# A scan whose beta comes for one half of the batch by broadcast DMA, with a reordered step, two parts buffers and other load orders

## The chip, the cores and the metric

The kernel runs on one core of a Trainium2 chip. The metric is the device time of one execution in microseconds; less is better. TensorE multiplies matrices, VectorE and ScalarE work element by element, GpSimd does light element work, and SyncE issues most DMAs.

## The reference

The input x is (32, 512, 256) in float32. Four layers are added to it in turn: recurrent attention, a routed feed-forward, causal attention of 16 heads, and the same feed-forward again. The change touches the first most:

```python
xp = silu(einsum('btd,ed->bte', layernorm(x), W_in))
k, v, q = (proj(W) for W in (W_k, W_v, W_q))     # 8 heads of 32
beta = sigmoid(proj(W_beta) + b_beta)
def step(S, inp):                                 # 512 steps in series; S is (32, 8, 32, 32)
    k, v, q, beta = inp
    kn = k / (norm(k) + 1e-06)
    delta = v - einsum('bhij,bhj->bhi', S, kn)
    S = tanh(beta[..., None] * S + delta[..., None] * kn[..., None, :])
    Sq = einsum('bhij,bhj->bhi', S, q)
    return S, Sq * silu(Sq)
x = x + out @ W_out.T
```

The feed-forward is a light network on every token, and a heavy one on 256 tokens of each batch row that a score picks.

## The kernel before, in words

The stages run one after the other, with a barrier between them: project_phase (layernorm, xp, k, v, q, beta), scan_phase, light_phase and router and heavy_phase of the first feed-forward, the q/k/v stage, attention, and the second feed-forward. Results pass from stage to stage through DRAM.

**Projections.** 32 tiles (8 groups of 4 batch rows by 4 blocks of 128 steps) go through TensorE, VectorE and ScalarE, software pipelined. For v and beta, ScalarE and VectorE split the float32 tile vb into three bf16 parts in one buffer, `parts` (first_part L720, first_rest L630, second_part, last_part). SP stores them as v rows and beta rows (`vR`, `bR`), and L720 of the next tile waits for `vb_stored`. SP's list loads the weights before x.

**Scan.** The 32 batch rows are two halves, u = 0 and 1 (four z each; the states of one half are 128 partitions by 1024). In a step each half does the following:

1. spread_beta (L216, TensorE): two bf16 products of 0/1 matrices with the rows of beta write beta, repeated over the columns, to PSUM `acc`.
2. product (L297, VectorE): acc = acc * state. It waits for spread_beta.
3. retrieve (TensorE): v rows spread (L223), then minus state times kn (L226, `kz`) onto them, in PSUM `ret`.
4. delta (L299, VectorE): `dm` is ret times a mask.
5. outer (L244, TensorE): adds the outer product of dm and k (`kr`) to acc.
6. tanh (L312, ScalarE): state <- acc, into the other of two state buffers.
7. readout (L234, TensorE, `qz`) into PSUM `sq`, and copy_out (L316, ScalarE) to `qo`.

TensorE's list holds the two halves against each other; of its order in step t these lines are the core:

```python
spread_beta(1, t, e, k)
outer(0, t, e, k)
retrieve(1, t, par, e, k)
readout(1, t, par, ...)
spread_beta(0, t + 1, e2, k2)
outer(1, t, e, k)
retrieve(0, t + 1, 1 - par, e2, k2)
readout(0, t + 1, 1 - par, ...)
```

VectorE's list is product and delta of half 0, then of half 1. The operands come in blocks of 8 steps, double buffered. GpSimd's `expand` makes the masked block-diagonal forms of the next block out of chunks of 32 steps: four pairs of kz (L192) and qz (L194), then eight kr (L198). SP issues 5 row loads a block (load_rows L115, L118), 8 stores of the outputs (L123), and every fourth block 6 chunk loads (L107, L108, L110). 64 blocks make the 512 steps; loops hold 8 blocks.

**q/k/v.** 32 tiles: TensorE turns the normalised rows, ScalarE copies them to the one `xlT` (L1720), and then come the products for queries, keys (L1660) and values. Queries and keys are split in parts and stored by SP (12 DMAs a tile), as are the values (L1611); x is loaded two tiles ahead (L1607).

## Time and profile before

| | us |
|---|---|
| median of three runs (7648.86 to 7656.02) | 7655.68 |
| the profiled execution's own time | 7662.13 |
| its span in the trace | 7660.4 |
| projections | 0 to 783 |
| scan, its opening included | 783 to 3400 (steps from 833) |
| first feed-forward, light stage and router | 3400 to 3945 |
| its heavy stage | 3945 to 4437 |
| q/k/v | 4437 to 4905 |
| attention | 4905 to 6725 |
| second feed-forward | 6725 to 7660 |

Over the span TensorE is busy 88%, its weight loads 48%, VectorE 61%, ScalarE 50%, GpSimd 38%; the mean granted TensorE clock is 0.944 of full speed. The DMAs move 653.47 MB in 1238752 packets. Engines overlap, so the shares don't add up, and a share over the whole span mixes stages with different limits; the stage table is what to go by.

### The profile page before, as it was taken

How to read it: one execution, taken by the hardware profiler on the slowest of the kernel's cores; microseconds unless marked ns; L12 is line 12 of the kernel's file. 1: busy time of each engine (PE TensorE's matmuls, PEld its weight loads, DVE VectorE, ACT ScalarE, POOL GpSimd, SP SyncE). 2: the span in 40 equal slices, each digit the busy share in tenths (PEclk: the TensorE clock that was granted, in tenths of full speed). 3: DMA queues.
4: the chain of work that ended last, by engine and by line, in shares of the span. 5: the costliest groups of instructions: out<-in, count | busy, mean ns of one | idle time of the engine just before them, and what ended most of it. 6: DMA issues, size and time to landing. Idle time of an engine off the chain costs nothing. (4 is left out here: it accounts for less than half of the span.)

```text
span 7660.4 us, 158862 instructions
## 1 busy us (share of the span) xinstructions
PE 6777.0 (88%) x56168; PEld 3698.8 (48%) x56168; DVE 4670.2 (61%) x7496; ACT 3835.0 (50%) x6068; POOL 2945.7 (38%) x2820
## 2 busy tenths in 40 slices
PE   8888699999999999989549978899999999973699
PEld 4444355555555555547336645333333333342466
DVE  6666566666666666658541146677777777765311
ACT  4555355555555555556522134466666666644211
POOL 0000677777777777741114300122222222220243
PEclk9999899999999999999769999899999999986799
DMA  4554443333432334227311146433333333252111
GB/s 134 165 156 155 69 60 44 46 45 41 62 46 40 45 46 55 36 43 217 110 35 58 49 149 207 134 87 84 83 88 82 85 84 83 75 186 83 43 58 44
DMA packets 1238752, 653.47 MB, mean 85 GB/s; under 512 B 650422, under 2 KB 1213116, under 8 KB 1238332
## 3 DMA queue, kind: packets, MB, share of 16 engines
q1 hardware_dynamic: 1219900, 597.26, 32.9%
q0 software_dynamic: 18432, 50.36, 2.1%
q8 instruction: 295, 4.83, 0.3%
q14 instruction: 125, 1.02, 0.1%
HBM read 360.34 MB, written 285.51 MB: 84 GB/s over the span
## 5 line engine op out<-in xcount | busy, mean ns | idle before, releaser
L312 ACT ACTIVATE state<-acc 128x1024 f32<-128x1024 f32 x1024 | 1048.8, 1024 | 1020.1 <-PE acc L244 1020.1
L297 DVE TENSOR_TENSOR acc<-acc,state 128x1024 f32<-128x1024 f32 x1024 | 1262.5, 1233 | 481.9 <-PE acc L216 462.0
L1994 DVE TENSOR_REDUCE atmx<-atqp 128x2 f32<-128x1024 f32 x1024 | 1252.6, 1224 | 404.1 <-PE atqp L1913 350.5
L2048 ACT ACTIVATE atal<-atkp 128x512 f32<-128x512 f32 x2048 | 1114.1, 599 | 681.3 <-PE atkp L1922 679.9
L244 PE MATMUL acc<-dm,kr 64*128 64x256 f32 x8192 | 1131.0, 392 | 17.7 <-issue 15.8
L192 POOL TENSOR_SCALAR kz<-kbuf,negq 128x512 f32<-128x512 f32 x256 | 655.8, 2562 | 638.9 <-PE acc L244 625.2
L244 PEld LDWEIGHTS acc<-dm,kr 64*128 64x128 f32 x8192 | 786.5, 187 | 88.6 <-issue 19.3
L1892 POOL TENSOR_SCALAR_AFFINE_SELECT atlow<-atal 128x512 f32<-128x512 f32 x512 | 324.8, 634 | 1214.1 <-ACT atal L2048 1214.1
L198 POOL TENSOR_SCALAR kr<-krow,rowaq 128x512 f32<-128x512 f32 x512 | 790.9, 1582 | 0.0
L1922 PE MATMUL atkp<-atqk 99*128 99x512 bf16 x2048 | 692.6, 387 | 53.5 <-DMA atqk<-atrow 3.7
L299 DVE TENSOR_TENSOR dm<-ret,colm 128x256 f32<-128x256 f32 x1024 | 435.1, 425 | 424.0 <-PE ret L226 424.0
L1913 PE MATMUL atqp<-atqk 96*128 96x512 bf16 x2048 | 619.6, 384 | 24.4 <-DMA atqk<-qk_dram 20.5
L234 PE MATMUL sq<-state,qz 128*32 128x256 f32 x8208 | 623.9, 381 | 0.5 <-ACT state L312 0.5
L226 PE MATMUL ret<-state,kz 128*32 128x256 f32 x8192 | 622.6, 381 | 0.0
L194 POOL TENSOR_SCALAR qz<-qbuf,headq 128x512 f32<-128x512 f32 x256 | 525.0, 2051 | 0.0
L216 PE MATMUL acc<-rows,spread_b 64*128 64x512 bf16 x2048 | 401.9, 389 | 134.4 <-POOL kr L198 71.6
L316 ACT COPY qo<-sq 128x256 f32<-128x256 f32 x1026 | 382.2, 373 | 177.2 <-PE sq L234 79.1
L216 PEld LDWEIGHTS acc<-rows,spread_b 64*128 64x128 bf16 x2048 | 98.5, 93 | 626.7 <-ACT state L312 510.5
L1934 PE MATMUL atpo<-atal,atone 128*32 128x512 f32 (+3 forms) x4096 | 382.3, 445 | 1.2 <-ACT atal L2048 1.0
L1922 PEld LDWEIGHTS atkp<-atqk 99*128 99x128 bf16 x2048 | 156.4, 96 | 467.6 <-ACT atal L2048 356.8
L234 PEld LDWEIGHTS sq<-state,qz 128*32 128x32 f32 x8208 | 247.1, 110 | 199.6 <-issue 3.6
L561 PE MATMUL p_vb<-w_vb,xp 128*128 128x512 f32 x512 | 268.6, 674 | 73.9 <-ACT vb L748 73.9
(356 smaller groups left out, 9607.9 us busy)
## 6 DMA issues: line engine op xcount, KB each, us to landing
qk_dram<-prparts SPq DMA_DIRECT2D x384, 128.0 KB
atqk<-qk_dram SPq DMA_DIRECT2D x256, 192.0 KB, 3.0
atqk<-qk_dram SPq DMA_DIRECT2D x256, 128.0 KB, 2.8
v_rows_dram<-parts SPq DMA_DIRECT2D x32, 768.0 KB, 4.2
b_rows_dram<-parts SPq DMA_DIRECT2D x32, 768.0 KB, 6.5
rows<-v_rows_dram SPq DMA_DIRECT2D x64, 384.0 KB
rows<-b_rows_dram SPq DMA_DIRECT2D x256, 96.0 KB
xt<-in_L_attn_a_x_dram SPq DMA_DIRECT2D x32, 512.0 KB, 6.2
```

Source lines behind the costliest of these rows:

```text
L192: nc.gpsimd.tensor_scalar(kz[:, e, :, :, q::4], kbuf[:, r, :, at].rearrange("p (g c) t -> p t g c", c=8), negq[:, q:q + 1], None, ALU.mult ...
L194: nc.gpsimd.tensor_scalar(qz[:, e, :, :, 8 * q:8 * q + 8], qbuf[:, r, :, at].rearrange("p (g c) t -> p t g c", c=8), headq[:, q:q + 1], No ...
L198: nc.gpsimd.tensor_scalar(kr[:, e, :, :, a, 32 * q:32 * q + 32], krow[:, r, at], rowaq[:, a, q:q + 1], None, ALU.mult).then_inc(expanded, 1)
L226: mm = nc.tensor.matmul(ret[32 * z:32 * z + 32, u, 0:256], kz[:, e, k, 4 * u + z], state[:, par, u, 256 * z:256 * z + 256], start=False, s ...
L234: mm = nc.tensor.matmul(sq[32 * z:32 * z + 32, u, 0:256], weights(4 * u + z), state[:, par, u, 256 * z:256 * z + 256], start=True, stop=Tr ...
L244: mm = nc.tensor.matmul(acc[:, u, 256 * z:256 * z + 256], kr[64 * w:64 * w + 64, e, k, u, a], dm[64 * w:64 * w + 64, u], start=False, stop ...
L297: nc.vector.tensor_tensor(acc[:, u], acc[:, u], state[:, par, u], ALU.mult).then_inc(scaled_ready[u], 1)
L312: nc.scalar.activation(state[:, 1 - par, u], acc[:, u], ACT.Tanh).then_inc(state_ready[u], 1)
L1913: mm = nc.tensor.matmul(qp[:, c % 2, s], qk[0:R3, r, 0, h, qb * P:qb * P + P], qk[0:R3, r, 1, h, :], start=True, stop=True)
L1922: nc.tensor.matmul(kp[:, w % 2], qk[0:R3 + 3, r, 1, h, kb * P:kb * P + P], qk[0:R3 + 3, r, 0, h, :], start=True, stop=True).then_inc(k_don ...
L1994: nc.vector.tensor_reduce(mx[:, e, 0, 2 * c:2 * c + 2], qp[:, c % 2], AX_X, ALU.max, negate=True).then_inc(mx_done, 1)
L2048: nc.scalar.activation(al[:, s, h], kp[:, w % 2], ACT.Exp).then_inc(ex_done, 1)
```

## The change

**Scan.** Half 0 has no spread_beta any more. The projections store its beta in float32 (`bF`), and the scan loads it, one row of 4 KB sent to 32 partitions, with 4 DMAs for every 4 steps (load_beta) issued from GpSimd's list behind `expand`; `beta0` is double buffered. The product of half 0 is acc = beta0 * state. spread_values, the v products split off from retrieve, stand ahead of outer(1) for half 0 and behind readout(0) for half 1. `kr` is loaded by 16 small DMAs a block in place of GpSimd's eight instructions on krow, and the first block's kz and qz are made by VectorE. `rows` is split in two, k and q chunks come in quarters, and SP waits for the last outer product of a block rather than its last retrieve.

**Projections.** `parts` has two buffers with a semaphore each; beta parts are stored for half 1 alone, and a store of plain beta for half 0, for which put_b waits. Two x loads stand ahead of the weights. **Light stages.** The loads of x and of the scan's outputs (cell) for the first tiles stand ahead of the constants. **q/k/v.** Two xlT buffers; the turn of the next tile stands between queries and keys; x loads stand ahead of the weights and are three tiles ahead; VectorE's and ScalarE's lists are reordered to match.

The core of the diff, with 8 columns of indentation left out:

```diff
-krow = sb("krow", [P, 2, TC, 2, 32])
...
-rows = sb("rows", [P, 2, TS, 2, 512], BF16)
+rows_v = sb("rows_v", [P, 2, TS, 256], BF16)
+rows_vb = sb("rows_vb", [P, 2, TS, 512], BF16)
+beta0 = sb("beta0", [P, 2, 4, 1024])
...
+EX = 8
+CONSTS = 18
+LOADS = 8 * 16
+ROWLOADS, STORES, BETALOADS = 22 * 16, 8 * 16, 4 * 16
...
-    def load_chunk(c, r):
-        now, part, at = bass.ds(c * TC, TC), bass.ds(c // (P // TC), 1), bass.ds(c % (P // TC) * TC, TC)
-        sp.dma_start(kbuf[:, r], kT[part, :, :, at].rearrange("o p g t -> p (o g) t")).then_inc(loaded[r], 16)
-        sp.dma_start(qbuf[:, r], qT[part, :, :, at].rearrange("o p g t -> p (o g) t")).then_inc(loaded[r], 16)
-        for z in range(4):
...
+    def load_chunk(c, r, quarters):
+        part, at = bass.ds(c // (P // TC), 1), bass.ds(c % (P // TC) * TC, TC)
+        for j in quarters:
+            g = slice(16 * j, 16 * j + 16)
+            sp.dma_start(kbuf[:, r, g], kT[part, :, g, at].rearrange("o p g t -> p (o g) t")).then_inc(loaded[r], 16)
+            sp.dma_start(qbuf[:, r, g], qT[part, :, g, at].rearrange("o p g t -> p (o g) t")).then_inc(loaded[r], 16)
     def load_rows(m, e):
         now = bass.ds(m * TS, TS)
-        sp.dma_start(rows[12:60, e, :, :, 0:256], vR[now].rearrange("t u z k c -> (z k) (t u) c")).then_inc(rows_loaded[e], 16)
+        for u, dst in enumerate((rows_v, rows_vb)):
+            sp.dma_start(dst[12:60, e, :, 0:256], vR[now, u].rearrange("t z k c -> (z k) t c")).then_inc(rows_loaded[e], 16)
         for w in (0, 1):
             for h in (0, 1):
-                sp.dma_start(rows[64 * w:64 * w + 12, e, :, :, 256 * h:256 * h + 256].rearrange("k t u c -> k (t u) c"),
-                             bR[now, :, 2 * w + h].rearrange("t u k c -> k (t u) c")).then_inc(rows_loaded[e], 16)
+                sp.dma_start(rows_vb[64 * w:64 * w + 12, e, :, 256 * h:256 * h + 256],
+                             bR[now, 2 * w + h].rearrange("t k c -> k t c")).then_inc(rows_loaded[e], 16)
+        for z in range(4):
+            for q in range(4):
+                sp.dma_start(kr[32 * z + q:32 * z + 32:4, e, :, :, z % 2, 32 * q:32 * q + 32].rearrange("c t u j -> c (t u) j"),
+                             kN[now].rearrange("t (u z) (c q j) -> z q c (t u) j", u=2, q=4, j=32)[z, q]).then_inc(rows_loaded[e], 16)
...
-        sp.wait_ge(ret_ready[1], m * TS + TS)
+    def block_ahead(m, e, rows_ahead, chunk):
+        sp.wait_ge(outer_ready[1], m * TS + TS + AHEAD)
         if rows_ahead:
             load_rows(m + 2, e)
...
+    def piece(n, k):
+        c = k // 4 + (2 if k % 4 >= 2 else 1)
+        return n * 2 + c, c % 2, [(k + 2) % 4]
...
     with sp.Fori(0, NS // 8 - 1) as n:
         for k in range(8):
-            after(n * 8 + k, k % 2, True, (n * 2 + 2 + k // 4, k // 4) if k % 4 == 2 else None)
+            block_ahead(n * 8 + k, k % 2, True, piece(n, k))
...
+    def load_beta(m, r):
+        now = bass.ds(m * TS + 4 * r, 4)
+        for q in range(4):
+            nc.gpsimd.dma_start(beta0[32 * q:32 * q + 32, r], bF[now, q].rearrange("t z c -> t (z c)").partition_broadcast(32)
+                         ).then_inc(beta_loaded[r], 16)
+    for r in (0, 1):
+        load_beta(0, r)
...
-        for a in (0, 1):
-            for q in range(4):
-                nc.gpsimd.tensor_scalar(kr[:, e, :, :, a, 32 * q:32 * q + 32], krow[:, r, at],
-                                        rowaq[:, a, q:q + 1], None, ALU.mult).then_inc(expanded, 1)
-    with pool.Fori(0, NS // 8) as n:
+    def betas_ahead(m):
+        for r in (0, 1):
+            pool.wait_ge(scaled_ready[0], m * TS + 4 * r - 4)
+            pool.sem_inc(passed, 1)
+            load_beta(m, r)
...
             expand(n * 8 + k, k // 4, k, k % 2)
+            betas_ahead(n * 8 + k)
...
+    def spread_beta(t, e, k):
+        pe.wait_ge(state_ready[1], t + 1)
+        for w in (0, 1):
+            mm = nc.tensor.matmul(acc[:, 1, 512 * w:512 * w + 512], spread_b[64 * w:64 * w + 64], rows_vb[64 * w:64 * w + 64, e, k],
+                                  start=True, stop=False, skip_group_check=True)
+        mm.then_inc(beta_ready, 1)
+    def open_acc():
+        for w in (0, 1):
+            mm = nc.tensor.matmul(acc[:, 0, 512 * w:512 * w + 512], spread_b[64 * w:64 * w + 64], rows_vb[64 * w:64 * w + 64, 0, 0],
+                                  start=True, stop=False, skip_group_check=True)
+        mm.then_inc(acc_opened, 1)
+    def spread_values(u, e, k):
+        for z in range(4):
+            nc.tensor.matmul(ret[32 * z:32 * z + 32, u, 0:256], spread_v[:, 32 * z:32 * z + 32], rows[u][:, e, k, 0:256],
+                             start=True, stop=False, skip_group_check=True)
+    def retrieve(u, t, par, e, k):
         pe.wait_ge(state_ready[u], t + 1)
-        for w in (0, 1):
-            mm = nc.tensor.matmul(acc[:, u, 512 * w:512 * w + 512], spread_b[64 * w:64 * w + 64], rows[64 * w:64 * w + 64, e, k, u],
-                                  start=True, stop=False, skip_group_check=True)
...
-                spread_beta(0, t + 1, e2, k2)
+                spread_values(0, e2, k2)
                 outer(1, t, e, k)
                 retrieve(0, t + 1, 1 - par, e2, k2)
                 readout(0, t + 1, 1 - par, lambda g: qz[:, e, k, g])
+                spread_values(1, e2, k2)
...
-    def step(t, par):
-        for u in (0, 1):
-            dve.wait_ge(beta_ready[u], t + 1)
...
+        nc.vector.tensor_scalar(kz[:, 0, :, :, q::4], kbuf[:, 0, :, 0:TS].rearrange("p (g c) t -> p t g c", c=8),
+                                negq[:, q:q + 1], None, ALU.mult).then_inc(expanded, 1)
+        nc.vector.tensor_scalar(qz[:, 0, :, :, 8 * q:8 * q + 8], qbuf[:, 0, :, 0:TS].rearrange("p (g c) t -> p t g c", c=8),
+                                headq[:, q:q + 1], None, ALU.mult).then_inc(expanded, 1)
+    dve.wait_ge(acc_opened, 1)
+    def delta(u, t):
+        dve.wait_ge(ret_ready[u], t + 1)
+        nc.vector.tensor_tensor(dm[:, u].rearrange("p (c i) -> p c i", i=N), ret[:, u, 0:256].rearrange("p (c i) -> p c i", i=N),
+                                colm[:].unsqueeze(2).to_broadcast([P, 8, N]), ALU.mult).then_inc(delta_ready[u], 1)
+    def step(m, k, t, par):
+        if k % 4 == 0:
+            dve.wait_ge(beta_loaded[k // 4], m * BETALOADS + BETALOADS)
+        dve.wait_ge(state_ready[0], t + 1)
+        nc.vector.tensor_tensor(acc[:, 0], beta0[:, k // 4, k % 4], state[:, par, 0], ALU.mult).then_inc(scaled_ready[0], 1)
+        delta(0, t)
+        dve.wait_ge(beta_ready, t + 1)
+        nc.vector.tensor_tensor(acc[:, 1], acc[:, 1], state[:, par, 1], ALU.mult).then_inc(scaled_ready[1], 1)
+        delta(1, t)
     with dve.Fori(0, NS // LOOP) as n:
         for s in range(LOOP * TS):
-            step(n * LOOP * TS + s, s % 2)
+            step(n * LOOP + s // TS, s % TS, n * LOOP * TS + s, s % 2)
...
+    def store_beta(B, tt, u):
+        if u:
+            sp.sem_inc(b_stored, 16)
+        else:
+            sp.wait_ge(b_sig, B * 4 + tt + 1)
+            sp.sem_inc(passed, 1)
+            sp.dma_start(bF[tt * P:tt * P + P, :, bass.ds(B, 1)].rearrange("t q o c -> t q (o c)"),
+                         vb[:, :, 1].rearrange("p q b c -> p q (b c)")).then_inc(b_stored, 16)
...
+        part = parts[:, tt % 2].rearrange("p s (q x c) -> p (s q) x c", q=4, x=2)
+        at = vR[tt * P:tt * P + P, u, bass.ds(B - 4 * u, 1)]
+        sp.dma_start(at.rearrange("t z k c -> t (z k) c"), part[:, :, 0]).then_inc(vb_stored[tt % 2], 16)
+        if u:
+            at = bR[tt * P:tt * P + P, bass.ds(B - 4, 1)]
+            sp.dma_start(at.rearrange("t z k c -> t (z k) c"), part[:, :, 1]).then_inc(vb_stored[tt % 2], 16)
+        else:
+            sp.sem_inc(vb_stored[tt % 2], 16)
...
+        if valid(m, b - 1):
+            store_beta(*before, u)
+            store_k(*before)
...
+    step(-1, 1, 0)
+    step(-1, 2, 0)
     loads(sp)
...
+            wait(dve, b_stored, n * 16)
...
-def steps(eng, step):
-    for j in range(-3, 4):
+def steps(eng, step, begun=0):
...
+        load_x(0, 0)
+        step(-1, 1)
+        with nc.allow_non_contiguous_dma(reason="small constants"):
+            sp.dma_start(w1_raw[:], w1.rearrange("(k p) m -> p k m", p=P)).then_inc(w_loaded, 16)
...
+            load_cell(0, 2)
+        steps(sp, step, 2)
...
-    with sp.Fori(0, NB // 2 - 1) as m:
+    for x, src in enumerate((Wq, Wk, Wv)):
+        sp.dma_start(w[:, x], src.rearrange("(k p) m -> p k m", p=P)).then_inc(w_loaded, 16)
+    load(2, 0)
+    with sp.Fori(0, NB // 2 - 2) as m:
         for e in (0, 1):
-            load(m * 2 + e + 2, e)
+            load(m * 2 + e + 3, 1 - e)
             store(m * 2 + e, e)
...
+    def tile(n, e, turn_ahead):
+        pe.wait_ge(xlT_done, done(n, 1))
+        queries_or_keys(n, e, 0)
+        if turn_ahead:
+            turn(n + 1)
+        queries_or_keys(n, e, 1)
+        values(n, e)
...
+        nc.scalar.copy(xlT[:, e], pa[:]).then_inc(xlT_done, 1)
+    def tile(n, e, m, turn_ahead, deviations_ahead):
         act.wait_ge(qk_stored[e], done(m, 0, 12 * 16))
-        for x in (0, 1):
-            act.wait_ge(qk_done, done(n, x + 1, 2))
-            nc.scalar.copy(parts[:, e, x, 0], pqk[:, x]).then_inc(p1, 1)
-        for x in (0, 1):
-            act.wait_ge(rest1, done(n, x + 1, 2))
-            nc.scalar.copy(parts[:, e, x, 1], rest[:, x]).then_inc(p2, 1)
+        act.wait_ge(qk_done, done(n, 1, 2))
+        nc.scalar.copy(parts[:, e, 0, 0], pqk[:, 0]).then_inc(p1, 1)
+        if turn_ahead:
+            put_turned(n + 1, 1 - e)
+        act.wait_ge(rest1, done(n, 1, 2))
+        nc.scalar.copy(parts[:, e, 0, 1], rest[:, 0]).then_inc(p2, 1)
+        if deviations_ahead:
+            deviations(n + 2, e)
```

## Rows read from the trace of the kernel before

**Rows 1.** Windows: length, PE, PEld, DVE, ACT, POOL busy (count), clock, DMA share, GB/s.
```profile
833.00:3400.00 2567.00, 2485.73 (x30736) 1380.86 (x30736) 1696.93 (x2048) 1430.65 (x2050) 1897.35 (x1008) 0.99 0.33 45
```

**Rows 2.** Timeline of the scan: start us, us, engine, line, operation [idle before <-releaser].
```profile
2007.18 1.23 DVE L297 TENSOR_TENSOR acc<-acc,state 128x1024 f32<-128x1024 f32 x1 [0.39 <-PE acc L216]
...
2008.11 1.03 ACT L312 ACTIVATE state<-acc 128x1024 f32<-128x1024 f32 x1 [0.94 <-PE acc L244]
2008.12 0.61 PE L226 MATMUL ret<-state,kz 128*32 128x256 f32 x8
...
2008.81 0.42 DVE L299 TENSOR_TENSOR dm<-ret,colm 128x256 f32<-128x256 f32 x1 [0.39 <-PE ret L226]
...
2009.19 0.39 PE L216 MATMUL acc<-rows,spread_b 64*128 64x512 bf16 x2
...
2009.42 1.09 PE L244 MATMUL acc<-dm,kr 64*128 64x256 f32 x8
...
2010.44 0.29 PE L223 MATMUL ret<-rows,spread_v 128*32 128x256 bf16 x4
...
2010.55 1.02 ACT L312 ACTIVATE state<-acc 128x1024 f32<-128x1024 f32 x1 [0.94 <-PE acc L244]
```

**Rows 3.** Timeline of SP's queue in the scan: first load of two blocks.
```profile
1999.21 0.33 SPq L115 DMA_DIRECT2D rows<-v_rows_dram  x1
...
2038.21 0.33 SPq L115 DMA_DIRECT2D rows<-v_rows_dram  x1
```

**Rows 4.** Projections: timeline of p_k products; waits of L720 (us, times).
```profile
54.43 3.62 PE L553 MATMUL p_k<-w_k,xp 128*128 128x256 f32 x16
...
73.36 3.62 PE L553 MATMUL p_k<-w_k,xp 128*128 128x256 f32 x16
...
94.04 3.62 PE L553 MATMUL p_k<-w_k,xp 128*128 128x256 f32 x16
...
738.03 3.62 PE L553 MATMUL p_k<-w_k,xp 128*128 128x256 f32 x16
...
  DMA b_rows_dram<-parts: 152.9, 31
```

**Rows 5.** Timeline of the q/k/v stage, TensorE and SP's queue.
```profile
4608.47 0.39 SPq L1611 DMA_DIRECT2D v_dram<-prvout  x1
...
4609.32 3.70 PE L1660 MATMUL prpqk<-prxlT,prwq 128*128 128x512 f32 x8 [1.30 <-ACT prxlT L1720]
...
4619.85 0.40 SPq L1607 DMA_DIRECT2D prxt<-x_dram  x1
...
4622.07 3.69 PE L1660 MATMUL prpqk<-prxlT,prwq 128*128 128x512 f32 x8 [1.30 <-ACT prxlT L1720]
```

**Rows 6.** Timeline of attention, and durations of L2012 over the span.
```profile
6711.74 0.63 POOL L1892 TENSOR_SCALAR_AFFINE_SELECT atlow<-atal 128x512 f32<-128x512 f32 x1 [2.67 <-ACT atal L2048]
6711.87 0.78 DVE L2012 TENSOR_TENSOR atxt<-atxt,aton 128x256 f32<-128x256 f32 x1
...
L2012 DVE TENSOR_TENSOR atxt<-atxt,aton x128: 424/425/780, 4932.2 to 6721.2; 128x256 f32<-128x256 f32 x128
```

**Rows 7.** Timeline of GpSimd's expansion in the scan.
```profile
2005.84 2.57 POOL L192 TENSOR_SCALAR kz<-kbuf,negq 128x512 f32<-128x512 f32 x1 [8.90 <-PE acc L244]
...
2010.29 2.58 POOL L192 TENSOR_SCALAR kz<-kbuf,negq 128x512 f32<-128x512 f32 x1
...
2023.62 12.34 POOL L198 TENSOR_SCALAR kr<-krow,rowaq 128x512 f32<-128x512 f32 x8
```

**Rows 8.** Two windows (columns as rows 1), GpSimd's DMA issues, issue to landing.
```profile
6729.00:6730.50 1.50, 0.00 (x0) 0.00 (x0) 0.00 (x0) 0.00 (x0) 0.00 (x0) 0.50 0.26 74
3948.50:3950.50 2.00, 0.00 (x0) 0.00 (x0) 0.00 (x0) 0.00 (x0) 1.39 (x3) 0.50 1.00 401
...
3951.42 0.95 POOL L1451 DMA_INDIRECT haxg<-xr_dram,haidx  x1 [0.30 <-issue]
...
x_dram<-hares,haidx POOLq DMA_INDIRECT x64, 2.4
```

More of the change, by code:

```diff
@@ L91, in scan_phase @@
         rows_loaded = [sem(f"s_rows{e}") for e in (0, 1)]
+        beta_loaded = [sem(f"s_bload{r}") for r in (0, 1)]
         stored = [sem(f"s_stored{e}") for e in (0, 1)]
@@ L468, in _ @@
         def _(sp):
-            loads(sp)
-            with nc.allow_non_contiguous_dma(reason="rows of 128 bytes"):
-                for f in range(2):
-                    src = b_beta.rearrange("(f q) i -> f q i", f=2)[f]
-                    sp.dma_start(bias[:, :, f], src.partition_broadcast(P)).then_inc(bias_loaded, 16)
             def load(B, tt):
@@ L513, in step @@
                 if valid(m, b - 1):
-                    store_parts(*before)
+                    store_parts(*before, u)
                 if valid(m, b):
                     store_q(m, b)
-            steps(sp, step)
-            for s in (k_stored, q_stored, kn_stored, vb_stored):
-                sp.wait_ge(s, (32 if s is vb_stored else 16) * TILES)
+            step(-1, 1, 0)
+            step(-1, 2, 0)
+            loads(sp)
+            with nc.allow_non_contiguous_dma(reason="rows of 128 bytes"):
+                for f in range(2):
+                    src = b_beta.rearrange("(f q) i -> f q i", f=2)[f]
+                    sp.dma_start(bias[:, :, f], src.partition_broadcast(P)).then_inc(bias_loaded, 16)
+            for j in range(-1, 4):
+                step(j // 4, j % 4, 0)
+            with sp.Fori(1, 4) as m:
+                for b in range(4):
+                    step(m, b, 0)
+            for b in range(4):
+                step(4, b, int(b > 0))
+            with sp.Fori(5, TILES // 4 - 1) as m:
+                for b in range(4):
+                    step(m, b, 1)
+            for j in range(TILES - 4, TILES + 1):
+                step(j // 4, j % 4, 1)
+            for s in (k_stored, q_stored, kn_stored, b_stored, *vb_stored):
+                sp.wait_ge(s, 16 * TILES)
         @block.gpsimd
@@ L870, in valid @@
             return not isinstance(m, int) or 0 <= m * 4 + b < NB
-        def steps(eng, step):
-            for j in range(-3, 4):
+        def steps(eng, step, begun=0):
+            for j in range(begun - 3, 4):
                 step(j // 4, j % 4)
@@ L1664, in tile @@
                     for k in range(2):
-                        mm = nc.tensor.matmul(pv[:, t], xlT[:, k, t * P:t * P + P], w[:, 2, k], start=(k == 0), stop=(k == 1))
+                        mm = nc.tensor.matmul(pv[:, t], xlT[:, e, k, t * P:t * P + P], w[:, 2, k], start=(k == 0), stop=(k == 1))
                 mm.then_inc(v_done, 1)
-                next_row()
-            tiles(pe, turn, tile)
+            def tile(n, e, turn_ahead):
[5 more added lines that the diff above has]
+                values(n, e)
+            turn(0)
+            with pe.Fori(0, NB // 2 - 1) as m:
+                for e in (0, 1):
+                    tile(m * 2 + e, e, True)
+            tile(NB - 2, 0, True)
+            tile(NB - 1, 1, False)
         @block.vector
@@ L1694, in tile @@
             def tile(n, e, m, next_row):
-                next_row()
                 for x in (0, 1):
@@ L1732, in tile @@
                 nc.scalar.copy(vout[:], pv[:]).then_inc(v_put, 1)
-            tiles(act, deviations, tile)
+            deviations(0, 0)
+            put_turned(0, 0, reused=False)
+            deviations(1, 1)
+            with act.Fori(0, NB // 2 - 1) as m:
+                for e in (0, 1):
+                    tile(m * 2 + e, e, m, True, True)
+            tile(NB - 2, 0, NB // 2 - 1, True, False)
+            tile(NB - 1, 1, NB // 2 - 1, False, False)
 def attention_phase(nc, tag, xin, qk_parts, v_rows, xout):
```

182 lines of the change are left out of this document (89 added, 93 removed).

## The prediction, made before the changed kernel ran

> **What bounds the kernel now.** The stages run one after another with a barrier between, so a gain in one is a gain in the whole. The change touches the projections (0 to 783 us), the scan's opening (to 833), the scan (833 to 3400), the openings of the two light stages, and the q/k/v stage (4437 to 4905). I read the busy times by stage first: the scan is a third of the time, and TensorE is in use for 2486 of its 2567 us [rows 1]. Then came the timelines of scan, projections and q/k/v, then the queues and the DMA rates.
>
> In the scan TensorE is busy, yet what times it is a ring [rows 2]. The tanh of one half starts at 2008.11 and lets that half's beta spread start at 2009.19, 1.08 us on. The outer products of the other half stand behind the spread in TensorE's list and start 0.23 later (2009.42). Their tanh starts 1.13 after them (2010.55). 1.08+0.23+1.13 = 2.44 us per half, 4.88 a step. A block of 8 steps takes 39.0 us by SP's loads (1999.21 to 2038.21) [rows 3]. 64 blocks are 2496 of the 2567 us; the other 71, loop turns and the like, the change leaves.
>
> In the projections one tile follows the other after 18.9 and 20.7 us, and then, over the 28 intervals from 94.04 to 738.03, after 23.0 us [rows 4]. What comes in is ScalarE's cast L720, which waits 31 times, 152.9 us in all, for the store of the one parts buffer [rows 4]. In q/k/v a tile takes 12.75 us (4609.32 to 4622.07), and TensorE idles 1.30 of it until the turned rows are copied, which starts only after the turn [rows 5].
>
> **The change part by part.**
>
> *Projections.* The second parts buffer gives L720 its slot a tile earlier. What is late next is TensorE, at 18.9 us in the interval before that wait begins. I take 19.0: 28x4.0+1.7 = 114 us less. A new wait, for the beta store ahead of put_b, I cost at nothing: a quarter tile or more lies between issue and need; without that cover half of the tiles lose some us. Bounds 0 (another store takes the place) and 114. x loads ahead of the weights, and a shorter tail: 8 us less, by one cast wait of 4.9 (152.9/31) at the end and about as much for x; bounds 0 and 12.
>
> *q/k/v.* The turn and its copy move under the key product and the 1.30 goes: TensorE could do 11.45. But SP, from one v store to the end of the next x load (4608.47 to 4620.25), is issuing nearly all the time: 14 DMAs, 11.8 us, 0.8 each [rows 5]. SP is late next. 31x(12.75-11.8) = 29 us less, and 4 at the opening, where x no longer waits behind the weights. Bounds 0 and 45.
>
> *Scan opening.* GpSimd's expansion ahead of step 0, four pairs of 4.45 and eight kr of 1.54 (12.34/8) [rows 7], is 30 us. Eight VectorE instructions and row loads take its place, but 8 beta DMAs now share the engines with the k and q loads, and 22 small DMAs follow. I take half, 15 us less, bounds 0 and 30.
>
> *Light openings.* Nine DMAs now stand ahead of the constants, for which VectorE's preparation waits: at 0.8 each [rows 5] at most 7, I take 5 us more; bounds -3 and 8.
>
> *Scan, order.* Half 0 needs no beta spread, and the v products stand where nothing waits. Half 1 still spreads, outer(0) behind it, and the ring becomes: spread 0.23, outer(0) 1.02 (2009.42 to 2010.44), retrieve to delta 0.69 (2008.12 to 2008.81), delta 0.42, 0.06 to outer(1), outer(1) to tanh 1.13, tanh to spread 1.08 [rows 2]. That is 4.63 a step, 37.0 a block: 2.0x64 = 128 us less if nothing else moves in.
>
> *Scan, what moves in.* The product of half 0 was acc (PSUM) by state, 1.23 us [rows 2]. It is now beta0 by state, both in SBUF; I keep 1.23. But in two places of the trace VectorE's L2012, which has both inputs in SBUF, starts inside a GpSimd instruction that reads SBUF, and then takes 0.78 us for 0.42. One stands in [rows 6]: GpSimd 6711.74 to 6712.37, L2012 6711.87 to 6712.65, 0.28 behind GpSimd's end. I read that as waiting for GpSimd's whole instruction, with 0.14 of start-up hidden. In the scan a pair of GpSimd's kz and qz takes 4.45 us (2005.84 to 2010.29) [rows 7], four pairs a block, 17.8 us. During them a step holds one product and one pair in series: 1.09+4.45-0.14 = 5.40 us, or 5.68 with nothing hidden. Four such steps and four of 4.63 are 40.1 to 41.2; once the product has some 0.7 to spare (its delta waits for the retrieve anyhow), so 39.4 to 40.5. I take 40.3, near the unhidden end, since two short cases are thin: 1.3x64 = 83 us more, instead of 128 less. Bounds 37.0 and 41.2. The removed kr work frees GpSimd, which bound nothing.
>
> The Trainium skill, "SBUF — State Buffer", section "Who interferes with whom", says that a VectorE instruction with two SBUF inputs and a GpSimd instruction that reads SBUF share a read interface, and that the second to start fully blocks. By that rule the block is the 40 us above, without it 37.0; rows 6 agree with it.
>
> *Scan, the queues.* SP issues 22+2+8 DMAs a block where it issued 5+8 and now and then 6. At 0.8 [rows 5] this is 26 us of 40, hidden by buffers a block deep; the packets are much the same in number. GpSimd issues 8 DMAs of 512 KB a block, 1.25 us each if they are like its indirect ones (0.95 and 0.30 between) [rows 8]. Four of them stand behind the expansion, which starts a step and some 1.1 us into the block (5.7), takes 17.8 and about 3.8 of waiting, and ends near 27.3. Their betas are due at 40.0, so 12.7 us are free for 2.1 MB. At the best rate in the trace, 401 GB/s, they take 5.2 us; at that of one row of 1 KB sent to 128 partitions, 74 GB/s, they take 28 [rows 8]; 2.4 us to land, as GpSimd's scatters have [rows 8], come on top. I take the first kind, as these rows are of 4 KB; both ends stay.
>
> **Sum.** -114-8-29-4-15+5+83 = -82 us. The sum is made against the profiled run, 7662.1 (span 7660.4), 6.4 above the median: 7580 there, 7574 on the median; I say 7575.
>
> **Rivals.**
> *A, no lock.* The two-input product runs beside GpSimd as the old one did. For it: only two cases, each behind an instruction of 0.63 us. Against: both show it. 83+128 = 211 less: 7364.
> *B, betas late.* The load issued behind the expansion becomes the bound. For it: 74 GB/s in the one clean broadcast. Against: 401 GB/s elsewhere, and longer rows. Every us beyond 12.7 costs 64. From 14.0 us on (2.1 MB in 11.6, 181 GB/s) the kernel is slower than before. At 150 GB/s (14+2.4) the block is 44.0, +237, 7811; at 74 it is 58 and 8730.
> The Trainium skill, same page, section "Door 1: The DMA port swizzle", says that 32 partitions reach 8 of 16 ports and gives 189 GB/s at 1 MiB. By that these loads take an estimated 11.1 us and the landing, 0.8 too long, +51, 7625. No row here shows such a transfer.
> *C, the projections keep 23 us.* A store ring or put_b takes the place: 114 more, 7688. Against: the interval of 18.9 had stores too, though fewer.
> *D, the scan's block stays 39* by something I miss: 7491.
>
> **Numbers.** Forecast 0.48, A 0.20, B 0.20 (slower in three quarters of it), C 0.06 (slower), D 0.06. A measurement here can't tell less than 0.2%, 15 us, from no change. Faster: 0.48+0.20+0.05+0.06 = 0.79; slower 0.18; within 0.03, taken from B and C. The forecast's own range is 7510 to 7640. The range for 8 in 10 takes in A, D, C and the milder B: 7340 to 7705.
>
> **What the changed profile would show.** Projections: starts of the p_k products 19.0 apart, no wait of L720 for a store. q/k/v: 11.8 a tile, SP without a pause. Scan: products of half 0 that start late or last 2 to 3 us in four steps of each block, those steps 5.4 to 5.7 beside others of 4.6, blocks of 40.3. Products of 1.23 throughout and blocks of 37 would be A; VectorE waiting for the DMA of beta0 would be B. I am wrong, too, if the idle time of TensorE in the stretched steps brings its granted clock, 0.99 in the scan now [rows 1], down.

## The result: 7468.3 us, ratio 0.9765

The changed kernel takes 7468.34 us (median of three, 7462.56 to 7489.05) against 7655.68 before: ratio 0.9765, 95% interval 0.9734 to 0.9795, 187 us less. The forecast was 7575, 81 less, with a range of 7340 to 7705. The sign and the range held; the size did not. The profiled execution took 7462.56 us, with a span of 7460.9, so against the profiled one of before it gained 199.5.

The page of the changed kernel, busy time and DMA queues (packets, MB, share of 16 engines):

```profile
PE 6638.2 (89%) x55146; PEld 3663.8 (49%) x55146; DVE 4698.5 (63%) x7507; ACT 3834.5 (51%) x6068; POOL 2451.3 (33%) x2809
...
q1 hardware_dynamic: 1188668, 580.52, 31.6%
q0 software_dynamic: 92160, 318.82, 18.3%
```

The queue of GpSimd's transfers now moves 319 MB. Busy times by stage (columns as in [rows 1]): projections, scan, q/k/v.

```profile
0.00:655.00 655.00, 615.24 (x2068) 351.35 (x2068) 496.63 (x853) 386.47 (x450) 0.68 (x6) 0.99 0.56 175
...
705.00:3231.00 2526.00, 2394.88 (x29708) 1361.09 (x29700) 1717.32 (x2048) 1427.65 (x2050) 1425.12 (x1008) 0.99 0.77 147
...
4271.00:4711.00 440.00, 390.52 (x1313) 222.68 (x1313) 280.46 (x564) 198.84 (x226) 5.09 (x17) 0.93 0.62 200
```

In the scan the DMA share went from 0.33 to 0.77 and the clock stayed at 0.99 [rows 1]. Where the 199.5 us went, from the first and last start of one operation of each stage in both traces:

| | forecast | measured |
|---|---|---|
| projections, first to last p_k product | -114 | -116.4 (705.9 to 589.5) |
| x ahead of weights, tail, scan opening | -8 -15 | -12.4 (-1.1 and -11.3) |
| scan | +83 | -40.3 |
| opening of the first light stage | +5 | +4.8 |
| q/k/v, first statistics to first attention product | -33 | -28.2 (435.9 to 407.7) |
| all else | 0 | -7 |

One term is far off, by 123 us, and it is the scan.

**Projections.** The p_k products start 18.9 apart throughout, where [rows 4] had 23.0. Timeline of TensorE:

```profile
72.73 3.19 PE L637 MATMUL p_k<-w_k,xp 128*128 128x256 f32 x14
...
91.67 3.19 PE L637 MATMUL p_k<-w_k,xp 128*128 128x256 f32 x14
```

The cast that waited 152.9 us for the store, now L805, no longer waits for a DMA (us, times):

```profile
L805 ACT CAST parts<-vb x32: 1897/1900/1902, 54.4 to 639.6; 128x2048 bf16<-128x2048 f32 x32
...
  ACT vb L798: 5.8, 30
```

**The scan's step.** Its median is 4.711 us, against 4.875 before and 4.63 in my ring. Timeline of one:

```profile
2000.41 1.13 PE L281 MATMUL acc<-dm,kr 64*128 64x256 f32 x8
...
2001.59 1.02 ACT L368 ACTIVATE state<-acc 128x1024 f32<-128x1024 f32 x1 [0.94 <-PE acc L281]
...
2002.66 0.39 PE L242 MATMUL acc<-rows_vb,spread_b 64*128 64x512 bf16 x2
2002.89 1.03 PE L281 MATMUL acc<-dm,kr 64*128 64x256 f32 x8
...
2003.85 0.64 PE L263 MATMUL ret<-state,kz 128*32 128x256 f32 x8
...
2004.55 0.42 DVE L345 TENSOR_TENSOR dm<-ret,colm 128x256 f32<-128x256 f32 x1 [0.22 <-PE ret L263]
2004.73 0.29 PE L256 MATMUL ret<-rows_v,spread_v 128*32 128x256 bf16 x4
...
2005.02 1.23 DVE L352 TENSOR_TENSOR acc<-beta,state 128x1024 f32<-128x1024 f32 x1
2005.13 1.13 PE L281 MATMUL acc<-dm,kr 64*128 64x256 f32 x8
```

Outer(1) at 2000.41, its tanh 1.18 on, spread 1.07 on, outer(0) 0.23 on, retrieve 0.96, delta 0.70, outer(1) 0.58: 4.72. I had 0.48 for delta to outer(1) and got 0.58, because outer(1) follows the end of delta (2004.97) by 0.16 and not by 0.06; the tanh comes 1.17 behind outer(1) (median) and not 1.13; and the retrieve comes 0.96 behind outer(0) and not 1.02. 4.63+0.10+0.04-0.06 = 4.71. TensorE has almost nothing to wait for in that step any more.

**The hold.** GpSimd's kz (L207) and qz (L209), and the product of half 0 (L352), in one of the worst places:

```profile
1427.57 2.60 POOL L207 TENSOR_SCALAR kz<-kbuf,negq 128x512 f32<-128x512 f32 x1
1427.63 2.17 DVE L352 TENSOR_TENSOR acc<-beta,state 128x1024 f32<-128x1024 f32 x1
1430.02 2.05 POOL L209 TENSOR_SCALAR qz<-qbuf,headq 128x512 f32<-128x512 f32 x1
```

The product is held, as I forecast, but not until GpSimd's instruction ends. It ends 0.37 ahead of it, and its 0.94 too much ends some 1.0 us after L207 began. Over all 512 products the duration follows from the start alone: beginning 0.0 us into a GpSimd instruction 2.17, 0.4 in 1.8, 0.6 to 0.7 in 1.5 to 1.7, 0.8 in 1.4 (54 of them behind an L209), 0.9 to 1.0 in 1.23 to 1.37, and from 1.1 on 1.23, with both kinds of instruction. 81 products last over 1.3 us, by 21 us together. The Trainium skill, "SBUF — State Buffer", "Who interferes with whom", has the second of the two fully blocked for the whole instruction of the first. The trace agrees that the second is held, and not with the length: held until 1.0 to 1.1 us into the instruction, not until its end at 2.0 to 2.6.

**Stops and turns.** Something I had not priced is in the scan. TensorE stops in the middle of its eight outer products, with no semaphore between them:

```profile
1105.56 1.02 PE L281 MATMUL acc<-dm,kr 64*128 64x256 f32 x7
...
1107.85 0.48 PE L281 MATMUL acc<-dm,kr 64*128 64x256 f32 x1 [1.27 <-issue]
...
1108.36 1.02 ACT L368 ACTIVATE state<-acc 128x1024 f32<-128x1024 f32 x1 [2.71 <-PE acc L281]
```

And at each turn of the loop of 64 steps everything waits. Here are VectorE's first product of the next turn, TensorE's first product, and the stretch behind it (length, TensorE busy, granted clock, DMA share, GB/s):

```profile
1019.76 1.23 DVE L352 TENSOR_TENSOR acc<-beta,state 128x1024 f32<-128x1024 f32 x1 [8.39 <-issue]
```

```profile
1022.05 0.61 PE L242 MATMUL acc<-rows_vb,spread_b 64*128 64x512 bf16 x2 [8.29 <-issue]
...
1017.00:1027.00 10.00, 4.95 (x34) 0.50 0.82 135
```

The granted clock is 0.50 there, the lower of the two levels (1.2 GHz), and the eight outer products behind the turn took 1.92 and 1.49 us where they take 1.03 and 1.13. So a turn costs twice: TensorE idles 7.3 to 8.7 us, and behind it the lower clock stands for 6.8 to 10.2 us, in each of the seven turns.

I measured them in all traces alike: a turn is what the last step of a loop body takes over the median step; the stops are what all other steps take over it. Before: stops 9 us, turns 57, changed: stops 45, turns 65. What I call stops holds the slow first steps behind a turn too: 8 of the 9 before, and 7 of the 45 changed. The other 38 us lie in 31 steps, mostly at the same steps of the loop body (block 2 step 0 and block 3 step 1 in seven of the eight bodies, block 4 step 2 in five). Step 0.164x512 = 84 less, stops 36 more, turns 7 more: 41 less, against 40.3 measured.

### The profile page after: what moved, and what is told of

It reads as the page before. It is cut to its first block and busy times, and to the rows that moved or that the text cites. A ratio compares the mean times of both kernels' runs of the same rounds, so it can differ in the third digit from the quotient of the medians.

```text
span 7460.9 us, 160834 instructions
## 1 busy us (share of the span) xinstructions
PE 6638.2 (89%) x55146; PEld 3663.8 (49%) x55146; DVE 4698.5 (63%) x7507; ACT 3834.5 (51%) x6068; POOL 2451.3 (33%) x2809
## 5 line engine op out<-in xcount | busy, mean ns | idle before, releaser
L281 PEld LDWEIGHTS acc<-dm,kr 64*128 64x128 f32 x8192 | 769.6, 187 | 282.0 <-issue 246.0
L207 POOL TENSOR_SCALAR kz<-kbuf,negq 128x512 f32<-128x512 f32 x252 | 677.0, 2686 | 526.1 <-PE acc L281 519.3
L355 DVE TENSOR_TENSOR acc<-acc,state 128x1024 f32<-128x1024 f32 x512 | 631.2, 1233 | 254.2 <-PE acc L242 254.2
L352 DVE TENSOR_TENSOR acc<-beta,state 128x1024 f32<-128x1024 f32 x512 | 653.2, 1276 | 92.9 <-issue 59.2
L175 POOL DMA_DIRECT2D beta<-b_full_dram x512 | 279.3, 549 | 1226.3 <-POOLq L32 655.5
L263 PE MATMUL ret<-state,kz 128*32 128x256 f32 x8192 | 664.3, 393 | 3.1 <-issue 3.1
L271 PE MATMUL sq<-state,qz 128*32 128x256 f32 x8208 | 645.5, 381 | 8.8 <-issue 8.2
L209 POOL TENSOR_SCALAR qz<-qbuf,headq 128x512 f32<-128x512 f32 x252 | 515.5, 2046 | 0.0
L271 PEld LDWEIGHTS sq<-state,qz 128*32 128x32 f32 x8208 | 270.6, 111 | 188.4 <-issue 13.5
L263 PEld LDWEIGHTS ret<-state,kz 128*32 128x32 f32 x8192 | 162.9, 108 | 349.7 <-issue 349.6
L2032 PEld LDWEIGHTS atqp<-atqk 96*128 96x128 bf16 x2048 | 196.1, 98 | 193.7 <-issue 27.5
```

What stands on the lines that cost most here:

```text
L207: nc.gpsimd.tensor_scalar(kz[:, e, :, :, q::4], kbuf[:, r, :, at].rearrange("p (g c) t -> p t g c", c=8), negq[:, q:q + 1], None, ALU.mult ...
L209: nc.gpsimd.tensor_scalar(qz[:, e, :, :, 8 * q:8 * q + 8], qbuf[:, r, :, at].rearrange("p (g c) t -> p t g c", c=8), headq[:, q:q + 1], No ...
L263: mm = nc.tensor.matmul(ret[32 * z:32 * z + 32, u, 0:256], kz[:, e, k, 4 * u + z], state[:, par, u, 256 * z:256 * z + 256], start=False, s ...
L271: mm = nc.tensor.matmul(sq[32 * z:32 * z + 32, u, 0:256], weights(4 * u + z), state[:, par, u, 256 * z:256 * z + 256], start=True, stop=Tr ...
L281: mm = nc.tensor.matmul(acc[:, u, 256 * z:256 * z + 256], kr[64 * w:64 * w + 64, e, k, u, a], dm[64 * w:64 * w + 64, u], start=False, stop ...
L352: nc.vector.tensor_tensor(acc[:, 0], beta0[:, k // 4, k % 4], state[:, par, 0], ALU.mult).then_inc(scaled_ready[0], 1)
```

## The experiments

All were timed in 3 rounds (the last but one of the table in 5) beside the kernel before. The columns come from the starts of the tanh of half 0 in the profiled execution of each; the opening runs from the last p_k product to the first retrieve. prod_psum, beta_thin and thin_psum leave out the true beta of half 0.

| kernel | us | ratio, interval | step | stops | turns | opening |
|---|---|---|---|---|---|---|
| before | 7655.7 | | 4.875 | 9 | 57 | 92 |
| changed | 7468.3 | 0.9734 to 0.9795 | 4.711 | 45 | 65 | 81 |
| prod_psum | 7497.0 | 0.9775 to 0.9808 | 4.712 | 72 | 65 | 81 |
| beta_thin | 7376.5 | 0.9615 to 0.9647 | 4.712 | 8 | 28 | 69 |
| thin_psum | 7366.6 | 0.9616 to 0.9645 | 4.711 | 5 | 23 | 67 |
| v_in_place | 7621.4 | 0.9930 to 0.9964 | 4.875 | 100 | 94 | 81 |
| before_v_ahead | 7579.0 | 0.9877 to 0.9910 | 4.764 | 6 | 46 | 91 |
| both_spread | 7410.0 | 0.9662 to 0.9696 | 4.765 | 14 | 36 | 63 |
| both_spread_loop32 | 7373.2 | 0.9617 to 0.9652 | 4.765 | 3 | 4 | 62 |
| loop32 | 7435.3 | 0.9694 to 0.9729 | 4.711 | 71 | 8 | 82 |
| parts_single | 7543.6 | 0.9842 to 0.9877 | 4.711 | 53 | 64 | 90 |
| spread_and_traffic | 7884.0 | 1.0284 to 1.0316 | 4.765 | 363 | 144 | 82 |
| both_spread_unrolled | 7367.6 | 0.9614 to 0.9640 | 4.765 | 0 | none | 62 |
| traffic_3kb | 7494.4 | 0.9756 to 0.9829 | 4.765 | 57 | 59 | 77 |

**Does the hold cost time?**

```diff
-nc.vector.tensor_tensor(acc[:, 0], beta0[:, k // 4, k % 4], state[:, par, 0], ALU.mult)
+nc.vector.tensor_tensor(acc[:, 0], acc[:, 0], state[:, par, 0], ALU.mult)
```

> The product of half 0 reads its own half of acc in place of beta0, so it has one SBUF input and the numbers of half 0 are no longer the reference's; the beta transfers and all waits stay. Theory 1 (short hold: a product with two SBUF inputs is held only when it starts in the first 1.1 us or so of a GpSimd expansion instruction; 81 products of the changed kernel are over 1.3 us, 21 us too long together): every product 1.23 us, scan about 20 us shorter, 7450. Rival 2 (no such hold, the long products come from the beta transfers that write SBUF): the long products stay long, 7468. Rival 3 (the 4 steps of expansion are each stretched as I predicted): over 100 us shorter.

All 512 products take 1.23, so the hold is what it was taken for, and the beta transfers did not lengthen them. But the kernel got no faster; its stops were larger (with four waits of ScalarE for an output store, 20 us together), so the run does not decide on the cost. thin_psum makes the same edit where the traffic is gone:

> beta_thin with the product of half 0 reading acc in place of beta0, as in prod_psum: neither the hold nor the traffic is left (half 0 does not compute the reference). Theory (the hold lengthens products by up to 0.9 us but falls where the product has slack, so it costs under 5 us): 7376 as beta_thin, and the 29 us that prod_psum lost were traffic. Rival (the hold costs what the long products sum to, 12 us): 7364. Rival 3 (a product that is not held is worse, by what it does to GpSimd): over 7390.

7366.6 against 7376.5, the intervals one upon the other, the step 4.71 in both. The times alone would not show a cost under some 15 us, but the steps do: beta_thin's steps away from the turns have no excess over the median, though nearly all of its 64 held products (12 us together, none over 0.40) stand in them. The 7 us by which the scans of the two differ stand at the turns. Longer holds stand in the changed kernel itself. The two longest (2.17 us) lengthened their step by 0.16, the next two (2.03) by 0.02; together the holds cost it under 1 us. The reason is in its timeline: delta of half 0 waits 0.64 us for its retrieve anyhow, and outer(0), at 2002.89, comes 1.35 after the end of a product that began at 2000.31 and took 1.23. A hold of up to 0.6 is free, and the longest, 0.94, made its step 4.87.

**What do the transfers cost?**

```diff
-nc.gpsimd.dma_start(beta0[32 * q:32 * q + 32, r], bF[now, q].rearrange("t z c -> t (z c)").partition_broadcast(32))
+nc.gpsimd.dma_start(beta0[32 * q:32 * q + 32, r, :, 0:128], bF[now, q, 0, 0:128].partition_broadcast(32))
```

> Each beta DMA of the scan sends rows of 512 B to 32 partitions in place of 4 KB rows: same number of DMAs and of rows, an eighth of the bytes; the rest of beta0 is a constant, so half 0 does not compute the reference. Theory F (TensorE stops for 0.5 to 1.8 us at fixed places of its loop body, four a loop, because the load of its next instructions stands behind the beta transfers): these stops are gone or below 0.2 us, the scan is 25 to 35 us shorter, 7440. Rival (the stops are a wait for kr or rows, or a cost of the place in the code): they stay, 7468. If the beta transfers also delayed the loop turns (9.3 us each), those get shorter; I expect them unchanged.

92 us less than the changed kernel, three times what I expected. The stops went from 45 to 8 (all 8 right behind a turn), and the turns too, from 65 to 28, which I had thought a fixed cost; the opening lost 12. So the bytes of the transfers cost 75 us in the steps. The reverse run adds unused transfers to both_spread (described below):

> both_spread with the broadcast transfers added and used by nobody: GpSimd issues the same 8 DMAs a block (rows of 4 KB to 32 partitions, at nearly the same times, here out of kN) into one buffer; VectorE waits for their landing as in the changed kernel. Theory F (the transfers alone lengthen turns, make stops and lengthen the opening; who reads beta0 has no part in it): step 4.77, stops of 1 to 2 us in some steps 0 to 2 of a block (some 40 us together where both_spread had 12), turns of 9 us, 60 together where it had 36: about 55 more in the steps, perhaps 15 in the opening, 7465 to 7480. Rival (the stops come from the new product or its waits): 7410 as both_spread.

Far too much. Each set went out one step later than in the changed kernel, and met SP's loads of kr. Timeline of SP's queue, and the waits of ScalarE (us, times, longest):

```profile
1500.45 22.90 SPq L120 DMA_DIRECT2D kr<-kN_dram  x16
...
1524.36 10.18 SPq L109 DMA_DIRECT2D qbuf<-qT_dram  x1
```

```profile
ACT qo L362 <- DMA cell_dram<-qo: 388.7, 29, 17.0
```

SP's issues drag while the engines are full (22.9 us for the 16 loads of kr, where a like group of the changed kernel took 16.0), so its stores go out late and ScalarE waits for the buffer. What tells here is a new wait and not the old one, so I set the timing right:

> both_spread with broadcast transfers that nobody uses, now double buffered and issued after the same steps as the changed kernel's (spread_and_traffic had one buffer, so each set went out a step later, met the kr loads, and SP's stores came late); rows of 3 KB in place of 4, so three quarters of the bytes. Theory F: the transfers alone bring back about three quarters of what separates both_spread from the changed kernel beside the step itself: stops and turns 48 together become 80 to 90, the opening 63 becomes 75 to 80, step 4.77: 7450 to 7470. Rival (what spread_and_traffic lost is a late store or late landing, and the transfers in their right place are hidden): 7410 to 7420.

It took 84 us more than both_spread, more than the 40 to 60 expected: stops 14 to 57, turns 36 to 59, opening 63 to 77, with nobody reading what was loaded. But the stops are of three kinds here. 20 us belong to four waits of ScalarE for an output store, the wait that spoiled spread_and_traffic; 24 stand in the first two steps behind a turn (14 in both_spread); and 13 are stops of TensorE like those of the changed kernel, of which both_spread has none. So transfers that nobody reads do make such stops, and lengthen turns and opening; that they account for all 38 us of the changed kernel rests on beta_thin. Seen in the changed kernel, in the 5 us around the stop at 1106:

```profile
q1 hardware_dynamic: 866, 0.43, 60.1%
q0 software_dynamic: 149, 0.50, 48.9%
q8 instruction: 1, 0.02, 1.7%
```

A packet of instructions moves in that window, over engines that are taken up fully. It began at 1104.80, and TensorE went on at 1107.85. The packet records of the traces tie the two further: outside the turns, the changed kernel has 19 stops of TensorE over 0.4 us without a releaser, and each of them ends 2.6 to 3.7 us after a 16 KB instruction packet has begun, though such packets come 10 us apart on average. In prod_psum it is 17 of 17 (2.7 to 3.6), in v_in_place 39 of 39 (2.6 to 3.5), in loop32 23 of 23 (2.5 to 3.1), in traffic_3kb 5 of 5 (3.0 to 3.9). both_spread and beta_thin move as many of these packets (253 and 244) and have no such stop. That TensorE waits for just this packet is still a reading, as the trace doesn't say whose instructions it holds, but it is a close one: the stops have no other releaser, mostly keep their places in the code, and go with the traffic. The Trainium skill, "Runtime: NRT & Kernel Launch", "Instruction fetch mechanics", says that a sequencer fetches its code in blocks over a DMA queue of its own, that this is mostly hidden, and that a taken branch out of the two blocks held forces a fetch before work goes on. The traces agree on the branch (every turn costs) and on "mostly hidden" where traffic is light (no stops of TensorE outside the turns), and not with a DMA share of 0.77 (38 us).

**Which part makes the step shorter?** The v products back in retrieve, the rest as changed:

```diff
+                spread_values(u, e, k)        # in retrieve, behind the wait for the state
-                        spread_values(0, e2, k2)
-                        spread_values(1, e2, k2)
```

> The v products of both halves stand in retrieve again, behind the wait for the state; everything else is the changed kernel. Theory (VectorE's delta stands between retrieve and outer, so 0.29 us more ahead of kz delays delta, and TensorE idles for it): the step goes from 4.71 to 5.1 or 5.2, the scan is 200 to 240 us longer, 7690, slower than the kernel before. Rival (TensorE's list is full, and only the sum of its work counts): the step stays near 4.7, 7470.

Neither: 4.88. Timeline:

```profile
2005.88 1.09 PE L282 MATMUL acc<-dm,kr 64*128 64x256 f32 x8
...
2006.90 0.29 PE L256 MATMUL ret<-rows_vb,spread_v 128*32 128x256 bf16 x4
...
2007.03 0.60 PE L264 MATMUL ret<-state,kz 128*32 128x256 f32 x8
...
2008.28 1.13 PE L282 MATMUL acc<-dm,kr 64*128 64x256 f32 x8 [0.22 <-DVE dm L342]
```

Only the v product of half 1 is in the path, and from outer(0) to outer(1) it takes 2.40 in place of 2.24. The turns and stops were larger too (94 and 100); why isn't known. And the kernel before with the v products ahead of spread_beta(0), and behind readout(0):

> The kernel before with only one thing changed: the v products stand ahead of the beta spread of half 0 and behind the readout of half 0. Both betas are still spread by TensorE. Theory (what times the old step is tanh, spread, outer, tanh of the two halves in turn, and the v products lie in idle time of TensorE): step 4.88, block 39.0, 7655, no change. Rival (the new order is what gives the shorter step, beta0 or not): step 4.7 and 7570.

The step is 4.764, and 77 us are gone with this move alone (57 in the step, 11 in the turns). Timeline:

```profile
2003.86 1.03 PE L246 MATMUL acc<-dm,kr 64*128 64x256 f32 x8
...
2004.94 1.02 ACT L318 ACTIVATE state<-acc 128x1024 f32<-128x1024 f32 x1 [0.94 <-PE acc L246]
...
2006.02 0.39 PE L216 MATMUL acc<-rows,spread_b 64*128 64x512 bf16 x2
...
2006.24 1.03 PE L246 MATMUL acc<-dm,kr 64*128 64x256 f32 x8
```

The ring is the same as in [rows 2], but the eight outer products take 1.03 where they took 1.09, and their tanh follows 1.08 behind them in place of 1.13. Twice that difference is the 0.11 of the step. What stands behind them in TensorE's list is now kz and not v, but that is not what did it: outer(1) takes 1.13, with its tanh 1.17 behind, in the changed kernel, where kz follows, and just the same in v_in_place, where v follows. What goes with the duration is how far ahead the first weights of the eight are loaded (PEld is the weight load):

```profile
2003.63 0.39 PE L216 MATMUL acc<-rows,spread_b 64*128 64x512 bf16 x2
2003.71 0.78 PEld L246 LDWEIGHTS acc<-dm,kr 64*128 64x128 f32 x8
```

These weights are loaded 0.155 ahead of the products at 2003.86, and that is the median of all; before it is 0.070, and for outer(1) of the changed kernel, whose weights wait for delta, 0.031. With 0.155, 0.070 and 0.031 the eight take 1.03, 1.09 and 1.13, in all six traces compared (before, before_v_ahead, changed, v_in_place, both_spread, beta_thin). Ahead of the beta spread now stand the bf16 v products, where the float32 readout stood; why the weights come earlier behind them isn't shown. So the four kernels make a table: with v in its place the step is 4.875 with beta0 or without; with v ahead 4.764 without and 4.711 with it. The broadcast is worth 0.05 a step, some 28 us.

**Without the broadcast.** The changed kernel, with the beta rows of both halves spread by TensorE again:

```diff
-    nc.vector.tensor_tensor(acc[:, 0], beta0[:, k // 4, k % 4], state[:, par, 0], ALU.mult)
+    nc.vector.tensor_tensor(acc[:, 0], acc[:, 0], state[:, par, 0], ALU.mult)
...
                         spread_values(0, e2, k2)
+                        spread_beta(0, t + 1, e2, k2)
...
-                expand(n * 8 + k, k // 4, k, k % 2); betas_ahead(n * 8 + k)
+                expand(n * 8 + k, k // 4, k, k % 2)
```

> The changed kernel without its main part: the beta of half 0 goes as bf16 rows through TensorE's spread again (ahead of the outer products of half 1, behind the v products), its product reads acc, and the broadcast transfers and the store of plain beta are gone. Everything else of the change stays (v products ahead, kr by DMA, parts and xlT buffers, load orders). Theory (beta0 gives 4.76 to 4.71 a step, 25 us, and its transfers take back some 74 us by delaying TensorE's instruction loads): step 4.76, no stops over 5.5 inside a loop body, turns of 6 to 8 us, 7430, about 35 faster than the changed kernel. Rival (beta0 is what makes the scan faster, as the change's name says): 7490 or more.

7410.0, 58 below the changed kernel and 20 below what I expected; the intervals of their ratios lie apart. Step 28 us more, stops 31 and turns 29 less, opening 18 less: 50 of the 58. The opening is seen in SP's queue: with the first eight broadcasts under way, one q load takes 17.87 us to issue (changed kernel),

```profile
662.84 17.87 SPq L110 DMA_DIRECT2D qbuf<-qT_dram  x1
```

and 1.66 without them (both_spread):

```profile
660.49 1.66 SPq L107 DMA_DIRECT2D qbuf<-qT_dram  x1
```

**The turns.** Loop bodies of 256 steps (`LOOP = 32` in place of 8), with and without the broadcast, and all 512 steps written out:

> The changed kernel with loop bodies of 256 steps in place of 64 in the scan, beta transfers kept. Theory: six of seven turns of 9.3 us go, and the stops inside the body (46 us) stay: 7412. Rival: the instruction loads that the turns bundled now meet beta transfers one by one, and the sum stays near 7468.

> As both_spread, with loop bodies of 256 steps in place of 64 in the scan: one turn in place of seven. Theory (a turn makes every engine wait some 7 us until its list is loaded again from the top of the body): 6 turns less, 7390 to 7400. Rival (the load of instructions costs the same wherever it falls, in a longer body too): as both_spread, 7430.

> both_spread with the 512 steps of the scan written out on TensorE, VectorE and ScalarE: no turn at all. Theory: the one turn of both_spread_loop32 (3.7 us) and what follows it (2 us) go, 7367. Rival (a list this long costs on its own): 7373 or more.

Without the broadcast the turns go and nothing comes in their place: 7373.2, and 7367.6 written out, which 5 rounds can't tell apart. With it (loop32) the turns fall by 57 and the stops rise by 26, of which 19 belong to two waits of ScalarE for an output store (20.3 us). 7435 lies between the two sides, and those waits, which neither had in it, are most of what parts it from the theory's 7412.

**The parts buffer.**

```diff
-nc.scalar.copy(parts[:, e, 0], vb[:].rearrange(...))
+nc.scalar.copy(parts[:, 0, 0], vb[:].rearrange(...))
-wait(act, vb_stored[e], uses * 32)
+wait(act, vb_stored[1 - e], (uses + e) * 32)
```

> The changed kernel with one parts buffer in the projections, as before: the cast of a tile waits for the stores of the tile before. Theory (the second buffer is what took the tile from 23.0 to 18.9 us): 23.0 again, 7580. Rival (for half 0 less is stored, 0.75 and 0.5 MB in place of two stores of 0.75, and that gave a part): 21 for the first 16 tiles and 23 for the others, 7550.

The rival held. The 16 tiles of half 0 take 20.1, the others 22.8, together 67 us more than with two buffers, of 116. Waits of the cast:

```profile
  DMA b_rows_dram<-parts: 69.9, 15
  DMA v_rows_dram<-parts: 34.6, 16
```

Less to store would have given 49 us by itself; two buffers give all of it either way (both_spread stores as much as before and has 18.9 too).

## Why the prediction was right and wrong

*Projections, q/k/v, light opening*: right, by their own steps: 18.9 with 19.0 forecast (-116.4 for -114), 28 for 33, 4.8 for 5. That the cover of put_b would hold is shown by the tiles.

*Scan, order*: 4.63 forecast, 4.71 measured, 41 us too good. The term mis-sized is "0.06 to outer(1)", 0.16 (0.15 in v_in_place, where no v products stand between); 0.04 more at the tanh and 0.06 less from outer(0) to the retrieve make the rest. And it hid who did it: the move of the v products gives 57 us with both betas spread, by making the outer products end sooner, and I had said of them only that they "stand where nothing waits".

*Scan, what moves in*: this step failed. "I read that as waiting for GpSimd's whole instruction" came out of two cases behind an instruction of 0.63 us. There the hold ended 0.49 into it (0.13 at the start of L2012, 0.36 too long), so near the end of so short an instruction that they could not tell a hold to its end from one that ends after 1.0 to 1.1 us of a long one. With it went "a step holds one product and one pair in series". Both the length (at most 0.94 too long) and the path (the product has 0.6 to spare) were wrong: 211 us were set against a cost under 1 us. Rival A, with 0.20, had the effect of this part right but not its mechanism: there is a hold, and it falls where it is free.

*Scan, the queues*: "hidden by buffers a block deep" held for the betas: VectorE waited 2.1 us for them in all. Rival B did not occur, but its rate was nearer than mine. The packets of GpSimd's queue, which in the scan carries only betas, show one set of four broadcasts (2.1 MB) in 9.9 to 12.1 us where it goes alone, median 10.5; here is one set, from 1317.2 to 1327.2, with 0.15 MB of other traffic beside it:

```profile
q0 software_dynamic: 576, 2.10, 89.8%
```

That is 173 to 211 GB/s, and not the 401 of "I take the first kind": the 5.2 us of transfer were half of what it takes. The 189 GB/s that the Trainium skill, "SBUF — State Buffer", "Door 1: The DMA port swizzle", has for such a destination agrees with it. It stayed hidden all the same: the last packets of the set that was needed at a block's start were through 1.2 to 11 us ahead of its product, median 2.3. spread_and_traffic, with each set one step later, is at 7884, though by ScalarE's waits (388.7 us) far more than by late betas (VectorE waited 36.5 us for them). What I had not priced is that TensorE's own instructions seem to come over the same engines. That took back 75 us of rival A's gain: beta_thin, at 7376, is about where A put the kernel, 7364. It does not show A's sum right: the step of 4.71 and shorter turns offset each other in it.

So the forecast missed by errors of opposite sign: 211 for the hold against 41 for the ring, 43 for stops and turns (36 and 7), and 3 of rounding in the 128: 123 net. That the time fell inside the range is in part luck, as two costs that I had not priced stood in for the one that did not come.

## What to carry to other kernels

A transfer that lands in time can still cost: count what it does to the DMA engines' share when code is being loaded, and look for stops marked "issue" that come at the same places of a loop. A value that TensorE rebuilds in 0.2 us is a poor thing to fetch at 512 KB a step. Try the parts of a change apart: here the reordering was worth 57 us and the broadcast that the change is named for 28, and dropping the broadcast gives 58 us more.

## What the runs showed of the hardware

- VectorE's product with two SBUF inputs is held only in the first 1.0 to 1.1 us of a GpSimd tensor_scalar of 2.0 to 2.6 us (changed kernel, 512 products); with one input in PSUM it never is (512 of 512 at 1.23 in prod_psum).
- A loop turn costs 3 to 6 us in beta_thin, thin_psum and both_spread, and 9 to 10 in the changed kernel with its DMA share of 0.77; a list of 512 steps without a loop had no stop at all. But turns of 7 to 10 stand in the kernel before too, with a share of 0.33, and of 6 to 8 in before_v_ahead. The clock has a part in it: behind six turns of the kernel before the granted clock was 0.50 for 6.8 to 13.7 us, and they cost 7.1 to 10.5; behind the seventh, where TensorE's longest idle time was 1.66 us, it stayed at 1.00, and that turn cost 1.9. In thin_psum turns with and without 3.4 us of the lower clock cost 2.8 to 3.6. Why the idle time of the turns before is so long stays open.
- Eight outer products took 1.03, 1.09 or 1.13 us with their first weights loaded 0.155, 0.070 or 0.031 ahead (medians of six traces); the 1.13 came alike with kz behind them (changed kernel) and with v (v_in_place).
- A set of four DMAs of 512 KB, rows of 4 KB sent to 32 partitions each, took 9.9 to 12.1 us, 173 to 211 GB/s (changed kernel).
- One DMA of SP took 17.9 us to issue while 4.2 MB of broadcasts were under way, and 1.7 without.
- After a stop of 2.4 us in prod_psum the outer products took 1.55 us in place of 1.13: from 1059.0 to 1062.4 the granted clock was 0.50, the level of 1.2 GHz. After the stop of 1.27 us at 1106 in the changed kernel it stayed at 1.00.
